# GpSimd's order in a fused recurrent, attention and expert kernel: a block's row scatters moved into the next step

**Trace summary.** The page is one execution under the profiler, slowest core; times in us unless marked ns, Lnnn a source line. Parts: engine busy times, 40 slices in busy tenths (PEclk is TensorE's granted clock), DMA queues, the critical chain, the costliest instruction groups (busy, mean ns, idle before and its releaser), DMA issues. The chain is left out here.

```text
span 659.1 us, 13193 instructions
## 1 busy us (share of the span) xinstructions
PE 504.9 (77%) x3693; PEld 416.2 (63%) x3722; DVE 434.3 (66%) x1443; ACT 338.7 (51%) x887; POOL 253.1 (38%) x263
## 2 busy tenths in 40 slices
PE   5778999999998998897888933342029999999950
PEld 3455848687686875765766823232029999999950
DVE  7526546867796895894884938266545677776736
ACT  4464566575757665665565442252115555555530
POOL 7402021150513208308318173625634444444540
PEclk9676979999999999799899875756559999999995
DMA  7900000000000001001001010100122222222229
GB/s 161 288 1 0 2 0 1 1 1 1 1 1 1 1 2 33 0 1 34 1 1 33 2 33 0 33 9 29 52 70 53 62 66 66 67 62 62 64 66 339
DMA packets 34400, 28.06 MB, mean 43 GB/s; under 512 B 6775, under 2 KB 30089, under 8 KB 34352
## 3 DMA queue, kind: packets, MB, share of 16 engines
q1 hardware_dynamic: 24144, 16.38, 8.9%
q0 software_dynamic: 4320, 8.47, 3.9%
q10 hardware_dynamic: 5888, 2.62, 1.4%
HBM read 16.30 MB, written 11.61 MB: 42 GB/s over the span
## 5 line engine op out<-in xcount | busy, mean ns | idle before, releaser
L1773 POOL DMA_INDIRECT expert_rows<-xrow,slot x64 | 65.1, 1017 | 86.2 <-DVE slot L1489 65.9
L1287 DVE TENSOR_TENSOR PT<-pS,D 128x512 f32<-128x512 f32 x64 | 41.1, 684 | 44.6 <-PE pS L874 44.6
L899 PEld LDWEIGHTS pO<-vext,PT 128*128 128x128 f32 x512 | 64.1, 195 | 8.4 <-issue 3.8
L899 PE MATMUL pO<-vext,PT 128*128 128x99 f32 x512 | 65.5, 275 | 0.9 <-DVE PT L1287 0.8
L1765 POOL TENSOR_TENSOR var<-var,mhalf 128x16 f32<-128x16 f32 x16 | 48.6, 3041 | 45.8 <-DVE var L1319 45.4
L1765 POOL TENSOR_TENSOR rs<-rs,mhalf 128x4 f32<-128x4 f32 x16 | 17.6, 1101 | 101.4 <-DVE rs L1405 67.4
L726 ACT ACTIVATE sz<-pA,b1f 128x128 f32<-128x128 f32 x144 | 41.1, 368 | 29.8 <-PE pA L1095 29.8
L726 ACT ACTIVATE sx<-pS,b1f 128x128 f32<-128x128 f32 x140 | 40.0, 368 | 29.3 <-PE pS L1095 29.3
L550 ACT ACTIVATE D<-pA 128x512 f32<-128x512 f32 x64 | 36.8, 593 | 29.9 <-remote 16.6
L1815 POOL DMA_INDIRECT expert_out<-yT,vs x36 | 35.7, 992 | 40.2 <-DVE yT L1628 33.7
L1815 POOL DMA_INDIRECT expert_out<-yT,vext x35 | 34.2, 978 | 43.2 <-DVE yT L1628 42.5
(11 more groups left out here) (323 smaller groups left out, 1302.6 us busy)
## 6 DMA issues: line engine op xcount, KB each, us to landing
vs<-expert_rows SPq DMA_DIRECT2D x36, 65.0 KB, 1.8
vext<-expert_rows SPq DMA_DIRECT2D x35, 65.0 KB
x_tok<-in_x SPq DMA_DIRECT2D x8, 256.0 KB, 6.3
w<-in_L_ffn_W SPq DMA_DIRECT2D x1, 2048.0 KB, 10.3
w<-in_L_ffn_W SPq DMA_DIRECT2D x8, 256.0 KB, 6.9
xT<-expert_out SPq DMA_DIRECT2D x4, 512.0 KB, 5.3
out<-x_tok ACTq DMA_DIRECT2D x8, 256.0 KB, 6.2
expert_rows<-xrow,slot POOLq DMA_INDIRECT x64, 2.3
```

What stands on the lines that cost most here:

```text
L899: last = mm(streamed(b, h % HPH), PT[:, h % 2, b, :], bc(vext2[t % 2][:, b, h, :], 1, COPIES), start=False, stop=(h % HPH == HPH - 1), ski ...
L1287: v.tensor_tensor(PT[:, h % 2].rearrange("p b i -> p (b i)"), pS[h % 2][:, :], D[:, h % 2].rearrange("p b i -> p (b i)"), ALU.mult).then_i ...
L1773: g.indirect_dma_start(xs, bass.IndirectOffsetOnAxis(slot[:, k, b:b + 1].bitcast(U32), 0), xrow[:, b, k, :], None).then_inc(sem(f"scattere ...
```

**Starting point.**

| what | value |
|---|---|
| median of 3 runs | 660.44 us (658.16 to 663.61) |
| the profiled execution | 661.24 us, of which 659.1 us are the span from its first to its last instruction |
| PE / DVE / ACT / POOL busy in the span | 77% / 66% / 51% / 38% |
| mean granted TensorE clock | 0.869 of full |
| steps 4 to 11 with their scatters | from some 213 us to 487 us of the span |

**Task.**

```python
x = x + mlstm(group_norm(x))                  # along 1024 tokens, 8 heads
t = tokens(x)
t = t + attention(layer_norm(t))              # mixes the 4 batch entries of a token, causal over them
t = t + experts(layer_norm(t))                # softmax router, top 2 of 8 experts
...
logits = xt @ Wr + br
top_p, top_idx = jax.lax.top_k(softmax(logits), 2)
h = gelu(xe @ W1 + b1);  y = h @ W2 + b2      # xe: the token's normalised row, per expert
out = (weights[:, :, None] * sel).sum(axis=1)
```

**Change tried.** In steps 5 to 8 GpSimd now issues the scatter of block t-5 (blocks 0 to 3), the first four DMAs behind `head_rstd(t-1, 1)` and ahead of the mixed rows' power, the other four behind that power and ahead of `row_scale`. In step 4 there is no scatter any more. From step 8 on the scatter of block t-4 (blocks 4 to 7) stands whole at the end of the step. Nothing else differs: the number of instructions is the same on each engine, and the other engines' orders are as they were.

```diff
             def step(t):
                 now, nxt = t < T, t + 1 < T
-                one, three, four = 0 <= t - 1 < T, 0 <= t - 3 < T, 0 <= t - 4 < T
+                one, three, four, five = 0 <= t - 1 < T, 0 <= t - 3 < T, 0 <= t - 4 < T, 0 <= t - 5 <= T - 5
                 if nxt:
                     values_scaled(t)
                 if one:
                     head_rstd(t - 1, 1)
+                if five:
+                    scatter(t - 5, (0,))
                 if three:
                     rsqrt(rs3[:, :], B, "var3_ready", t - 2, "rs3_ready")
-                if four:
-                    scatter(t - 4, (0,))
+                if five:
+                    scatter(t - 5, (1,))
                 if three:
                     row_scale(t - 3)
-                if four:
-                    scatter(t - 4, (1,))
                 if now:
                     skipped(t)
                 if one:
                     rsqrt(rs1[:, :], B, "var1_ready", t, "rs1_ready")
                 if now:
                     head_rstd(t, 0)
+                if four and t >= T:
+                    scatter(t - 4, (0, 1))
```

**After the run.** Run time went down by 3.0%.

The changed kernel takes 641.0 us (median of 4 runs, 638.42 to 642.0) where the kernel before takes 659.97 (4 runs, 658.16 to 663.61): a ratio of 0.970, 95% interval 0.9648 to 0.9752. The forecast of 637 was 4 us too low; its range held the time. The profiled execution took 640.11 us with a span of 638.3, 20.8 less than before.

What follows compares the result with a forecast made beforehand. GpSimd was taken to be late at step ends, its powers queued behind scatter DMAs. Gains and losses of 17.2 - 4.6 + 9.9 + 1.2 = 23.7 us gave 637 us, range 626 to 649 (8 in 10).

Steps and rivals of the forecast that it cites:

- Starts of steps 5 and 6: Without the scatter, these starts fall to step 4's 9.59 us between scores: 5.3 and 6.9 us gained.
- Rival D: A low clock or ScalarE sets the starts of steps 5 to 7: 646 us; 0.22 together with A's small case.
- Start of step 7: VectorE's two waits for GpSimd, 3.84 and 1.16 us, go: 5.0 us gained.
- Middles of steps 5 and 6: ScalarE's `xrow` waits for the DMAs behind the power, delaying `gate_exps`: 2.3 us lost in each step.
- Middle of step 7: `xrow` waits 5.83 us longer, `xtT` comes about 5.05 later and TensorE's clock falls: `lg` 6.85 us later.
- the 1.8 for the clock: In step 7, TensorE's low clock after idling lengthens `fc` and `logits` by 0.9 us each.
- Steps 8 and 9: VectorE's waits for `rs1` go and the softmax starts earlier: 9.9 us gained, counted without step 7's 6.85.
- One sign: In step 8, VectorE would wait for the scatter before its write to `xrow`; no size given.
- Steps 10 and 11: `row_scale` no longer stands between a block's scatter halves: 1.2 us gained before the last landing.
- A: Four DMAs hold up the mixed rows' power: steps 5 to 8, 658 us, 0.06; step 8 only, 642, 0.22 with D.
- B: The half behind the power is starved beside VectorE, DMA distance 2.7 us or more: slower, 665 us at 3.0; chance 0.04.
- C: Mid-step waits are absorbed and `lg` stays at 384.11: larger gain, 627 us; chance 0.13.

Runs made afterwards that it cites:

- rows late: The changed kernel with ScalarE's `send_rows` moved behind `gate_exps`, which also moves ahead of `route_rows`: 638.82 us, ratio 0.9652.
- two-buffer kernel: The changed kernel with two buffers each for `xrow` and `slot`, GpSimd's order untouched: 622.31 us, ratio 0.941.
- tail alone: The kernel before with only the change's end: scatter as before in steps 4 to 7, whole at the step's end from step 8: 654.69 us, ratio 0.9898.
- two buffers in before: The kernel before, GpSimd's order kept, with two buffers each for `xrow` and `slot`: 656.5 us, ratio 0.9927.
- unsplit kernel with rows late: The changed kernel with all eight DMAs of blocks 0 to 3 ahead of the mixed rows' power and `send_rows` behind `gate_exps`: 629.5 us, ratio 0.9532.

**Why the prediction was right, and where its sizes were off.**

*Starts of steps 5 and 6*: 5.3 and 6.9 forecast, 5.21 and 6.78 measured, and within 0.1 of this in every kernel with blocks 0 to 3 in the next step, but for the two with rows late (-5.62 and -5.60 in step 5, -4.67 and -6.21 in step 6). Taking the start of step 4, which has all of the work but the scatter, as the measure of what is late next was sound. Rival D needed these starts to be bound by something else; they weren't.

*Start of step 7*: 5.0 forecast, 3.74 measured. The step that failed is "there I take VectorE's two waits for GpSimd": both went, but behind them stood TensorE's scores of the attention, 1.33 ahead of `esc` in the rows above. I had not asked there what is late next, as I had for steps 5 and 6, though the same 1.33 stands ahead of `esc` at the start of step 4 in before.

*Middles of steps 5 and 6*: 2.3 each forecast, 2.82 and 2.87 measured. The mechanism (ScalarE's `xrow` waits for the last of the four behind the power) is what the two-buffer kernel shows. The size: from the power's end at 278.72 to `xrow` at 286.00 are 7.28, not 6.52, since the first and the third of the four DMAs took 1.39 and 1.23 where the pattern I had taken the 4.06 from has 1.03 and 0.96, and the landing 2.60 instead of 2.46. That lies within the bound of 1.1 per half that was kept for the range.

*Middle of step 7*: 6.85 forecast, 6.08 measured. The step that failed is the 1.8 for the clock. `xrow` is 371.15 - 364.59 = 6.56 behind the power's end (6.52 forecast), and `xtT` came 5.24 later against the power's input (5.05 forecast). Too large was the clock's part: 1.8 forecast, and what is left of the 6.08 is 0.84. The granted clock in the two stretches in question:

```profile
288.00:293.00 5.00, 4.24 (x23) 4.25 (x24) 2.34 (x6) 4.90 (x13) 2.40 (x3) 0.66 0.00 0
...
375.00:380.00 5.00, 4.85 (x17) 3.06 (x18) 0.57 (x2) 2.65 (x4) 4.25 (x3) 0.69 0.00 0
```

These means lie between the two levels, 0.50 (1.2 GHz) and 1.00 (2.4 GHz). The clock fell in step 7 as I had said, but it was back before the two groups for which I had charged it: from 379.8 to 382 it was 1.00, and `fc` and `logits` took 1.13 and 1.05, as before. Slow was the up-projection (line 806) ahead of them, with 2.98 instead of 1.98. The clock fell in the middle of step 5 as well, for which I had nothing.

*Steps 8 and 9*: -16.75 forecast, -15.64 measured. From the power's end at 395.20 to `xrow` at 401.74 are 6.54, as forecast. The 1.1 that lacks lies mostly ahead of it: `hn` came 2.58 after `lg`, not 1.8, because VectorE waited 0.78 for ScalarE's squares (`dsq`, at 383.04), which stand on ScalarE behind the late `xtT`. One sign was wrong: VectorE's write to `xrow` in step 8 (402.26) waits for no scatter, as it comes after the landing anyway.

*Steps 10 and 11*: 1.2 forecast, 1.82 measured. The mechanism holds for the last block: from the start of its mixed rows' power to the start of block 6's last DMA were 14.51 in before (454.17 to 468.68) and are 13.48 (435.56 to 449.04), 1.03 less; the tail alone, with the same order there, has 13.49. The other 0.8 lie ahead of that power.

*Not in the forecast*: 0.81 between the starts of steps 4 and 5. I had followed `sx` only as an instruction set free. Free, it runs beside VectorE's gate. VectorE's gate of steps 4 and 5 in the changed kernel:

```profile
241.10 0.74 DVE L1249 TENSOR_TENSOR g<-gpre,lc 32x128 f32<-32x128 f32 x1
241.87 0.80 DVE L1252 TENSOR_TENSOR_SCAN g<-g,rcar 32x128 f32<-32x128 f32 x1
...
285.37 0.27 DVE L1249 TENSOR_TENSOR g<-gpre,lc 32x128 f32<-32x128 f32 x1
285.67 0.47 DVE L1252 TENSOR_TENSOR_SCAN g<-g,rcar 32x128 f32<-32x128 f32 x1
```

and GpSimd's `sx` beside the first of them:

```profile
241.01 1.39 POOL L1760 TENSOR_SCALAR sx<-xact,vecs 128x512 f32<-128x512 f32 x2
```

In step 4 the two take 0.74 and 0.80, in step 5 (and in step 4 of before) 0.27 and 0.47: 0.8 lost. Every kernel with the new order loses 0.4 to 0.8 here, the two with the old order in step 4 (tail alone, two buffers in before) 0.02 at most. In the two with rows late `sx` begins only behind the gate, at 243.03 and 242.42: there the gate takes 0.27 and 0.47, and instead two instructions of `places_out` beside `sx` are longer (the one that writes `dest`, line 1480, 0.47 instead of 0.17, and the cast to `slot` 0.30 instead of 0.17).

*The sum*: 23.7 forecast, 20.8 measured. The missing 3 are 1.3 from the start of step 7, 1.1 from the middles of steps 5 and 6, 0.8 from step 4 and 1.1 from step 8, less 0.8 and 0.6 that came out better; the first row's +0.97 and the rest's -1.16 nearly cancel, which is luck.

*The other rivals*. A, that four DMAs don't fit ahead of the power: they fit in all steps, and in step 5 so do eight. B, starvation of the half behind the power: the longest DMA there took 1.42 (in step 6), a distance of 1.72 to the next, and B needed 2.7. The rule weighed for B (the Trainium skill, page "SBUF — State Buffer", section "Who interferes with whom": VectorE can lock the port through which GpSimd writes descriptors) is not borne out as a cost of any size: with two buffers the same DMAs, 1.42 at most, delay nobody by more than the 0.3 to 0.7 left in the middles. C, that nobody feels the middles' waits: of the waits of 3.77, 3.27 and 5.80 the middles lost 2.82, 2.87 and 6.08.

**What to carry to other kernels.**

When a queue is cleared, ask of every instruction set free what it will run beside, and of every wait that goes which engine is late next, at each place anew. Moving a transfer later moves its landing later: before splitting it around an urgent instruction, look up who reuses its source buffer, since a single buffer turned the later half into a wait that cost more than delaying the urgent instruction by it. The same edit may be worth little in one order and much in another: the second buffer gave some 5 us in the old order and 19 in the new one.

**What was not expected of the hardware.**

VectorE's `nb` at the start of step 6 took 1.90 us, where the same instruction takes 0.15 to 0.19 nearly everywhere else (rows above). The rows of VectorE and of GpSimd there:

```profile
305.36 1.90 DVE L1360 SCALAR_TENSOR_TENSOR nb<-mv,rs 128x4 f32<-128x4 f32 x1
```

```profile
305.28 1.97 POOL L1752 TENSOR_TENSOR vs<-vext,gtok 128x1056 f32<-128x1056 f32 x1
```

GpSimd's `vs` began 0.08 earlier, and both end at 307.25 within 0.01. Four other kernels with this order show the same 1.90. It is not the only such place: in step 3 of the kernel before `nb` took 1.57, begun 0.42 after a `vs`, and in the unsplit kernel with rows late 0.95, begun 1.03 after it, and it ended within 0.02 of `vs` both times. In the kernel with rows late alone `vs` was over before `nb` began at the start of step 6 (300.57 and 301.12), and `nb` took 0.15. The Trainium skill, page "SBUF — State Buffer", section "Who interferes with whom", says that a VectorE instruction with two inputs in SBUF contends with a GpSimd instruction that reads SBUF, and that whoever starts first holds the shared ports for its whole length. The trace agrees here: `nb` reads two tiles and ends with `vs` and not before. For `sx` beside the gate it agrees only in part: the scan, with two inputs, was longer wherever `sx` ran beside it (0.71 to 0.89, else 0.47), but the subtraction ahead of it, with two inputs too, took 0.74 in the changed kernel and 0.27 in the two-buffer kernel, where `sx` had begun 0.09 before it in both. Where the subtraction was short `sx` was long instead (1.60 for its two instructions, in the changed kernel 1.39). Why the one or the other goes first is open.

TensorE's granted clock fell behind some short waits: after 1.99 us ahead of `down` (line 980) in step 5 the 16 matmuls took 3.23, where the two-buffer kernel without that wait has 2.05:

```profile
288.76 3.23 PE L980 MATMUL pG<-wdnT,yT 128*128 128x128 f32 x16 [1.99 <-ACT qT L525]
```

```profile
283.96 2.05 PE L977 MATMUL pG<-wdnT,yT 128*128 128x128 f32 x16
```

The granted clock is 0.66 in the first stretch (window above), a mean of its two levels of 1.2 and 2.4 GHz, and 1.00 in the second. In this trace TensorE thus lost 1.2 us in its own work besides the wait. But the waits alone do not tell when the clock falls: in step 1 the changed kernel and the kernel before with two buffers have the same work and the same two waits of TensorE (0.85 and 0.42), and the granted clock fell to 0.50 behind them in the one and stayed at 1.00 in the other (the two windows below the ledger). The up-projection there took 5.54 and 3.80.
